# Norms of the opening spread over two attentions, and later stages reordered

**Profile.** How to read it: one execution, slowest core, us unless ns; L and a number is a source line. 1 busy time by engine, 2 the same in 40 slices (tenths; PEclk the granted TensorE clock), 3 DMA queues, 4 the chain that set the end, 5 groups by cost and what they waited for, 6 DMA issues and landing times. The chain is left out here.

```text
span 2687.9 us, 49848 instructions
## 1 busy us (share of the span) xinstructions
PE 2259.9 (84%) x18732; PEld 1740.7 (65%) x18732; DVE 1745.4 (65%) x3229; ACT 1092.4 (41%) x1712; POOL 643.9 (24%) x716
## 2 busy tenths in 40 slices
PE   0799989899989978999968888999888879887655
PEld 0666658755658856999955545888744447776633
DVE  6366665656655566787747775776477766676575
ACT  0344435344444343666614443343234431212454
POOL 2233331212211134142123331001012220001165
PEclk9999999899998897999979998999799998899877
DMA  2111110000001122666411100000000000001000
GB/s 79 46 71 70 70 48 13 13 9 8 8 5 46 44 87 79 216 223 214 148 48 32 31 24 4 4 9 9 19 8 15 15 10 3 2 2 49 1 12 20
DMA packets 41470, 121.95 MB, mean 45 GB/s; under 512 B 5913, under 2 KB 20912, under 8 KB 33009
## 3 DMA queue, kind: packets, MB, share of 16 engines
q1 hardware_dynamic: 32736, 76.19, 8.1%
q0 software_dynamic: 8592, 43.85, 4.8%
HBM read 90.91 MB, written 29.10 MB: 45 GB/s over the span
## 5 line engine op out<-in xcount | busy, mean ns | idle before, releaser
L616 DVE TENSOR_REDUCE a_top<-a_ps_unit 128x4 f32<-128x1024 f32 x128 | 157.0, 1226 | 187.0 <-PE a_ps_unit L758 186.4
L528 ACT ACTIVATE b_probs<-b_ps_unit 128x1024 f32<-128x1024 f32 x128 | 131.2, 1025 | 285.3 <-PE b_ps_unit L776 284.4
L528 ACT ACTIVATE a_probs<-a_ps_unit 128x1024 f32<-128x1024 f32 x128 | 131.7, 1029 | 245.6 <-PE a_ps_unit L780 245.6
L616 DVE TENSOR_REDUCE b_top<-b_ps_unit 128x4 f32<-128x1024 f32 x128 | 156.9, 1226 | 113.3 <-PE b_ps_unit L758 113.1
L776 PE MATMUL b_ps_unit<-b_qk 32*128 32x256 f32 x1024 | 94.0, 436 | 57.4 <-DVE b_top L616 37.1
L429 POOL TENSOR_TENSOR b_o_lo<-b_o_one,b_o_hi 128x256 fp32r<-128x256 f32 x64 | 46.6, 728 | 376.0 <-ACT b_o_hi L534 376.0
L429 POOL TENSOR_TENSOR a_o_lo<-a_o_one,a_o_hi 128x256 fp32r<-128x256 f32 x64 | 47.0, 734 | 326.9 <-ACT a_o_hi L534 326.9
L129 PE MATMUL experts_ps_h<-experts_x_t_hi,w_hi 128*128 128x256 f32 x368 | 108.3, 294 | 10.1 <-DVE experts_x_t_lo L2077 10.1
L637 DVE RECIPROCAL a_o_one<-a_ps_out 128x256 f32<-128x256 f32 x64 | 111.9, 1748 | 6.8 <-PE a_ps_out L814 5.7
L776 PE MATMUL a_ps_unit<-a_qk 32*128 32x256 f32 x1024 | 91.4, 425 | 28.7 <-DVE a_top L616 16.4
L758 PE MATMUL b_ps_unit<-b_qk 32*128 32x256 f32 x1024 | 94.4, 436 | 24.1 <-ACT b_probs L528 22.6
(11 more groups left out here) (529 smaller groups left out, 7626.4 us busy)
## 6 DMA issues: line engine op xcount, KB each, us to landing
regions<-a_zero SPq DMA_DIRECT2D x16, 1024.0 KB, 5.2
late_w_raw_up<-w_up SPq DMA_DIRECT2D x7, 1028.0 KB, 6.5
late_w_raw_down<-w_down SPq DMA_DIRECT2D x7, 1024.0 KB, 5.0
results<-experts_y_out SPq DMA_DIRECT2D x23, 256.0 KB, 4.1
x<-x SPq DMA_DIRECT2D x2, 2048.0 KB, 8.9
raw<-w_f SPq DMA_DIRECT2D x32, 128.0 KB, 2.2
raw<-w_tree SPq DMA_DIRECT2D x16, 256.0 KB, 2.8
raw<-w_swiglu SPq DMA_DIRECT2D x16, 240.5 KB, 2.7
```

What stands on the lines that cost most here:

```text
L528: act.activation(probs[t][:, :, :], ps_unit[:, :, S:2 * S], ACT.Exp, scale=scale).then_inc(exped.sem, 1)
L616: dve.tensor_reduce(top[:, i, :].rearrange("p (j r) -> p j r", r=32)[:, :, at_top], ps_unit[:, :, 0:S], AX.X, ALU.max).then_inc(maxed.sem, 1)
```

**Old kernel.**

| what | value |
|---|---|
| three runs | 2692.87, 2688.86, 2686.79 us |
| the profiled execution's own time | 2690.43 us |
| its span in the profile | 2687.9 us |
| PE busy | 2259.9 us (84%) |
| DVE busy | 1745.4 us (65%) |
| ACT busy | 1092.4 us (41%) |
| POOL busy | 643.9 us (24%) |
| mean granted clock of TensorE | 0.939 |

**Task.**

```python
def _layernorm(x, axis=-1, eps=1e-05):
    m = jnp.mean(x, axis=axis, keepdims=True)
    v = jnp.var(x, axis=axis, keepdims=True)
    return (x - m) / jnp.sqrt(v + eps)
...
# L0_xattn: _ln is the same norm with a gain and an offset
        x = _ln(xx, ln1_g, ln1_b)
        x = x + _mha(x, x, ..., causal=True)
        x = _ln(x, ln2_g, ln2_b)
        return x + _mha(x, ee, ..., causal=False)
...
    x = x + _L0_xattn_ref(_layernorm(x, axis=-1), ctx_512, ...)
    x = x + _L0_ffn_ref(_layernorm(x, axis=-1), ...)          # router and 8 experts
    x = x + _L1_xattn_ref(_layernorm(x, axis=-1), ctx_512, ...)
    x = x + _L1_ffn_ref(_layernorm(x, axis=-1), ...)          # trees
    x = x + _L2_xattn_ref(_layernorm(x, axis=-1), ctx_512, ctx_512, ...)
    x = x + _L2_ffn_ref(_layernorm(x, axis=-1), ...)          # swiglu: 8 routed units, 2 shared
    x = x + _L3_xattn_ref(_layernorm(x, axis=-1), ctx_512, ctx_512, ...)
    x = x + _L3_ffn_ref(_layernorm(x, axis=-1), ...)          # ternary weights, rounded inputs
```

**Patch.** The opening loads and norms only the first four tiles (two batches). The weights land in eight pieces in the space of x, and VectorE makes their low parts between the steps of the norm. The other twelve tiles go through the two norms, gain and offset inside attention a1, two batches ahead, on VectorE with GpSimd's power for the root. The context is normed batch by batch in attention a2. In `router`, GpSimd waits for a chunk's norm before it cuts weights, and one step is placed a unit earlier. In `swiglu`, x_in has two buffers, the loops are unrolled, the next chunk is prepared while the current one runs, the two shared units are summed one after the other, and TensorE waits for the stores by halves. In `ternary`, TensorE computes both products of the next tile before it transposes the last one, ScalarE rounds before it copies out, and VectorE adds into x one tile later.

```diff
+            def first_root(b, k):
+                pool.wait_ge(first_varied.sem, first_varied.at(b - 2, 4 * k + 3))
+                pool.tensor_tensor(first_rstd[:, :], first_spread[:, :], kit.power[:, 0:TB], ALU.pow
+                                   ).then_inc(first_rooted.sem, 1)
...
+                if entry and more and not last:
+                    first_root(b + 2, 0)
                 mask(pool, b, 1, 0)
                 mend(b, 0)
                 if not last:
                     low_kv(b + 1)
                     low_q(b + 1)
+                if entry and more and not last:
+                    first_root(b + 2, 1)
...
+            def first_statistics(b, k, src):
+                kit.apart(dve)
+                for i in range(TB):
+                    last = dve.bn_stats(first_stats[:, i, :], src[:, b * TB + i, :])
+                last.then_inc(first_varied.sem, 1)
+                dve.wait_ge(first_varied.sem, first_varied.at(b - 2, k + 1))
+                kit.apart(dve)
+                for i in range(TB):
+                    last = dve.bn_aggr(first_mean_var[:, i, :], first_stats[:, i, :])
+                last.then_inc(first_varied.sem, 1)
+                dve.wait_ge(first_varied.sem, first_varied.at(b - 2, k + 2))
+                dve.tensor_scalar(first_spread[:, :], first_mean_var[:, :, 1], EPS, None, ALU.add
+                                  ).then_inc(first_varied.sem, 1)
+            def first_norm(b):
+                dve.wait_ge(first_rooted.sem, first_rooted.at(b - 2, 1))
+                for i in range(TB):
+                    t = b * TB + i
+                    last = dve.tensor_scalar(kit.x1[:, t, :], kit.xo[:, t, :], first_mean_var[:, i, 0:1],
+                                             first_rstd[:, i:i + 1], ALU.subtract, ALU.mult)
+                last.then_inc(first_varied.sem, 1)
+                dve.wait_ge(first_varied.sem, first_varied.at(b - 2, 4))
+                first_statistics(b, 4, kit.x1)
+            def second_norm(b):
+                dve.wait_ge(first_rooted.sem, first_rooted.at(b - 2, 2))
+                for i in range(TB):
+                    x = kit.x1[:, b * TB + i, :]
+                    last = dve.scalar_tensor_tensor(x, x, first_mean_var[:, i, 0:1], rows["ln1_g"][:, :], ALU.subtract,
+                                                    ALU.mult)
+                last.then_inc(first_varied.sem, 1)
+                dve.wait_ge(first_varied.sem, first_varied.at(b - 2, 8))
+                for i in range(TB):
+                    x = kit.x1[:, b * TB + i, :]
+                    last = dve.scalar_tensor_tensor(x, x, first_rstd[:, i:i + 1], rows["ln1_b"][:, :], ALU.mult, ALU.add)
+                last.then_inc(first_varied.sem, 1)
+            def vary(b, fresh=False):
+                if fresh:
+                    dve.wait_ge(first_varied.sem, first_varied.at(b - 2, 9))
+                    kit.apart(dve)
                 if returns:
                     dve.wait_ge(returns.added.sem, returns.added.at(b, TOP * TB))
                     kit.apart(dve)
                 for i in range(TB):
                     tile = in_x[:, b * TB + i, :]
                     last = dve.bn_stats(stats[:, i, :], tile)
+                    if kv == "norm":
+                        last = dve.bn_stats(stats[:, TB + i, :], kit.ctx_n[:, b * TB + i, :])
                 last.then_inc(varied.sem, 1)
                 dve.wait_ge(varied.sem, varied.at(b, 1))
                 kit.apart(dve)
-                for i in range(TB):
+                for i in range(seen):
                     last = dve.bn_aggr(mean_var[:, i, :], stats[:, i, :])
                 last.then_inc(varied.sem, 1)
                 dve.wait_ge(varied.sem, varied.at(b, 2))
...
                 for i in range(TB):
                     last = dve.tensor_scalar(n_in[:, i, :], in_x[:, b * TB + i, :], mean_var[:, i, 0:1], rstd[:, i, :],
                                              ALU.subtract, ALU.mult)
-                if kv == "norm":
-                    last = dve.tensor_copy(ctx_now[:, :, :], kit.ctx_n[:, bass.ds(b * TB, TB), :])
+                    if kv == "norm":
+                        last = dve.tensor_scalar(ctx_now[:, i, :], kit.ctx_n[:, b * TB + i, :],
+                                                 mean_var[:, TB + i, 0:1], rstd[:, TB + i, :], ALU.subtract, ALU.mult)
                 last.then_inc(normed.sem, 1)
...
+                    if entry and ahead and m == 0:
+                        first_statistics(b + 2, 0, kit.xo)
+                    if entry and ahead and m == 1:
+                        first_norm(b + 2)
+                    if entry and ahead and m == 2:
+                        second_norm(b + 2)
                     if m == 2 and ahead:
                         back(b + 2)
                     if m == 3 and ahead:
-                        vary(b + 2)
+                        vary(b + 2, entry)
...
+            back(1)
+            vary(1)
             if rows:
                 dve.wait_ge(rows_in.sem, rows_in.at(0, len(rows)))
+            if entry:
+                rest_in = kit.counter("ctx_in")
+                dve.wait_ge(rest_in.sem, rest_in.at(0, 2))
             tops(0, 0, 0)
             tops(0, 0, 1)
             lower(0, 0)
-            back(1)
...
+                sp.dma_start(kit.xo[:, 0:seen, :], dram["x"][:, 0:seen, :]).then_inc(x_in.sem, 16)
+                for k in range(pieces):
+                    sp.dma_start(raw[:, piece(k)], dram["w_a1"][:, piece(k)]).then_inc(landed[k].sem, 16)
+                    if k == 3:
+                        sp.dma_start(gain[:, :], dram["rows"]["ln1_g"].broadcast_to([P, C])).then_inc(const_in.sem, 16)
+                        sp.dma_start(offset[:, :], dram["rows"]["ln1_b"].broadcast_to([P, C])).then_inc(const_in.sem, 16)
                 sp.dma_start(kit.ident[:, :], dram["ident"]).then_inc(const_in.sem, 16)
                 sp.dma_start(kit.tri[:, :, :], dram["tri"]).then_inc(const_in.sem, 16)
                 sp.dma_start(kit.cols[:, :], dram["cols"]).then_inc(const_in.sem, 16)
                 sp.dma_start(kit.lower[:, :, :], dram["lower"]).then_inc(const_in.sem, 16)
                 sp.dma_start(kit.steps[:, :], dram["steps"]).then_inc(const_in.sem, 16)
-                for n in range(1, weight_passes):
-                    fetch.load(sp, n)
+                sp.dma_start(kit.xo[:, seen:NT, :], dram["x"][:, seen:NT, :]).then_inc(rest_in.sem, 16)
+                sp.dma_start(kit.ctx_n[:, :, :], dram["ctx"]).then_inc(rest_in.sem, 16)
             @block.gpsimd
             def _(pool):
...
                 for j in range(4):
                     pool.memset(kit.first[32 * j:32 * j + 1, :].bitcast(F32), 1.0).then_inc(powered.sem, 1)
                     pool.wait_ge(powered.sem, powered.at(0, 5 + j))
...
+                for n, k in enumerate((3, 7)):
+                    pool.wait_ge(varied.sem, varied.at(0, k))
+                    pool.tensor_tensor(rstd[:, :], spread[:, :], kit.power[:, 0:seen], ALU.pow).then_inc(rooted.sem, 1)
             @block.scalar
             def _(act):
-                for n in range(weight_passes):
-                    fetch.cut_high(act, n)
+                for k in range(pieces):
+                    act.wait_ge(landed[k].sem, landed[k].at(0, 1))
+                    act.activation(kit.w_hi[:, piece(k)], raw[:, piece(k)], ACT.Identity
+                                   ).then_inc(high.sem, 1)
             @block.vector
             def _(dve):
-                def normalise(n, src, to):
-                    for t in range(NT):
+                def low(k):
+                    dve.wait_ge(high.sem, high.at(0, k + 1))
+                    dve.tensor_tensor(kit.w_lo[:, piece(k)], raw[:, piece(k)],
+                                      kit.w_hi[:, piece(k)].bitcast(F32), ALU.subtract).then_inc(low_done.sem, 1)
+                def vary(k, src):
+                    for t in range(seen):
                         last = dve.bn_stats(stats[:, t, :], src[:, t, :])
                     last.then_inc(varied.sem, 1)
-                    dve.wait_ge(varied.sem, varied.at(n, 1))
-                    kit.apart(dve)
-                    for t in range(NT):
+                    dve.wait_ge(varied.sem, varied.at(0, k + 1))
+                    for t in range(seen):
                         last = dve.bn_aggr(mean_var[:, t, :], stats[:, t, :])
                     last.then_inc(varied.sem, 1)
-                    dve.wait_ge(varied.sem, varied.at(n, 2))
+                    dve.wait_ge(varied.sem, varied.at(0, k + 2))
                     dve.tensor_scalar(spread[:, :], mean_var[:, :, 1], EPS, None, ALU.add).then_inc(varied.sem, 1)
...
                 dve.wait_ge(x_in.sem, x_in.at(0, 1))
-                normalise(0, kit.x, kit.x1)
-                dve.sem_inc(varied.sem, 1)
-                normalise(1, kit.x1, kit.x1)
+                vary(0, kit.xo)
+                for k in range(2):
+                    low(k)
```

(197 more changed lines are left out.)

133 lines of the change are left out of this document (43 added, 90 removed).

**Effect.** The kernel now needs 4.1% less time.

The changed kernel takes 2580.2 us (median of 4 runs, 2577.2 to 2582.5) against 2689.8 us for the kernel before (now the median of 4 runs): a ratio of 0.9592, 95% interval 0.9575 to 0.9608, so 109.6 us less.

What follows compares the result with a forecast made beforehand. The prediction took the opening as serial and bound by VectorE, and TensorE as the fuller engine in the first attention. Its terms, -53 + 9 + 2 - 15 - 12 = -69 us, gave 2620 us, range 2592 to 2650 us.

Steps and rivals of the forecast that it cites:

- The opening, forecast -53 us: Opening: with four tiles instead of 16 normed there, it ends near 23 us instead of near 76 us, 53 us saved.
- The norms in the first attention, forecast +9 us: First attention: the rest of the norm, moved into six batches at about 4 us of VectorE each, costs 9 us.
- the charge of 1.5 us a batch: First attention: norms stand in order between row maxima and the mask TensorE waits for, costing 1.5 us in each of six batches.
- the way by which the forecast saw the kernel slower: First attention: VectorE stalls on GpSimd's square roots, 12 us in each of six batches, kernel near 2710 us; slower had chance 0.02.
- The context in the second attention, forecast +2 us: Second attention: the context's norm, moved there, costs 2 us.
- Swiglu, forecast -15 us: Swiglu: more distance, a second x_in and stores by halves remove about 15 us of TensorE's 17.8 and 7.6 us waits.
- Ternary, forecast -12 us: Ternary: the next tile's up-product no longer stands behind TensorE's 37.2 us wait for GpSimd; a third, 12 us, is saved.
- The router, forecast nothing: Router: the change's two lines there were counted as nothing.

**Why the prediction was right in direction and wrong in size.**

**Main cause.** Two parts make most of the 109.6 us. The opening ends at 20.9 us instead of 76.4 us: with the old opening alone put back the kernel took 2625.1 us against 2580.2 us, 44.9 us more. The new swiglu takes 193.3 us instead of 230.4 us: with the old swiglu alone put back the kernel took 2610.6 us, 30.4 us more. Together that is 75 us in the kernel's time; in the traces the two stages, less the 5.3 us that the moved norms cost in the attentions, give 87 us of 109. The rest is told by the traces of the other stages alone, most of it ternary (9.2 us), the router (7.0 us) and two later attentions (10.9 us); ternary was not put back.

The forecast of 2620 us was a sum of stages, and it missed 2580.2 us by 40 us, below its range. By the traces swiglu gave 22 us more than its term, the norms in the first attention cost 7 us less, the router, counted as nothing, gave 7 us, and the two later attentions, which had no term, 11 us; the wide attention took 5 us back, and the other terms were off by 1 to 3 us each.

**The opening, forecast -53 us: right.** The trace shows -55.5 us, from rates of 16 tiles carried over to four.

**The norms in the first attention, forecast +9 us: too dear.** VectorE got the 4 us a batch that were forecast (26.4 us over six), but the stage grew by 2.1 us, and with the old opening it was 2.1 us shorter again. The step that failed is the charge of 1.5 us a batch: the norms stand in VectorE's order ahead of values that TensorE waits for, and the forecast took it that TensorE would wait for a part of them. It measured 0.35 us a batch. TensorE's waits for the masked values, new there, came to 5.0 us, while its waits for the exponentials fell from 9.7 to 4.1 us. VectorE did not stall on GpSimd's roots either, the way by which the forecast saw the kernel slower: it waited 0.8 us for roots in the whole stage. The context in the second attention, forecast +2 us, measured +3.2 us.

**Swiglu, forecast -15 us: the step that failed most.** The prediction took a part of TensorE's 25.4 us of waits and nothing else; it had no term for the products themselves. First, the waits fell by 22.9 us, to 2.5. Second, the same products ran in 188.8 us of TensorE busy time instead of 203.2 us, while the time at the low clock (1.2 GHz, half the full clock) fell from 39.7 to 11.1 us. With the old swiglu back both returned: 29.5 us idle, 201.8 us busy, 35.8 us at the low clock. Of this, 20.5 us came in six short drops, two at each of the three borders between chunks of rows. No trace with the new stage has a drop there, and with only the work across a border put back in its old order two came back. The extra busy time fits the clock: half of the 24.7 us more at 1.2 GHz is 12.4 us, against 13.0 us measured.

All these drops stand at waits: each began between 0.6 us before and 1.6 us after the end of one. The Trainium skill, TensorE: Matmul & The Clock Gate, section "HAM oscillation — how this bites in real kernels", tells of a loop whose few products are each time followed by a longer wait for a transfer, and in which the clock falls at every wait, so that the next products start cold. These traces agree in the place of the drops, but not in that every wait has one: a border has three waits of 1.5 to 3.3 us and two drops. That the waits bring the drops is borne out by throwaway products put into them: where these cut a wait from 2.05 to 1.21 us, four times, the drop behind it was gone. It was not shown for waits filled whole: the idle time fell by 11.6 us and the low clock by 7.7 us, and the kernel stayed at 2608.9 us, as the throwaway products took the time that the waits had taken.

Within swiglu, putting only the order at the chunk's border back cost 13.2 us of the stage (206.5 us) and 9.5 us of the kernel (2589.8 us). The rest of the stage's gain lies with what that run kept: the second x_in, the shared units summed one after the other, the stores by halves and the unrolled loops, which were not run apart. The waits that did not return point to the first two (2.80 us at each of three borders, and 2.05 us reduced to 0.61 us in each of four chunks).

**Ternary, forecast -12 us: near in number, by luck.** The trace shows -9.2 us, and six more traces of the new form 11 to 13 us. The forecast counted a third of TensorE's 37.2 us of waiting for GpSimd, because GpSimd and the buffer of hidden values stay as they are. But nearly all of that wait went, to 2.7 us; in its place TensorE waits 22.8 us for ScalarE's copy (3.8 us before) and 5.8 us for VectorE (0.2 us before). The next engines in the chain, which the forecast did not name, set what was left.

**The router, forecast nothing, without a reason given: missed 7.0 us.** VectorE's norm of a tile took 0.69 us in the median and up to 1.44 us while GpSimd cut weights beside it, in the kernel before as well as in the changed kernel without the line that makes GpSimd wait, and 0.41 us with GpSimd held until the norm is done. Each slow norm took about as long as the GpSimd instruction beside it: near 0.69 us beside copies of 0.61 to 0.68 us, near 1.43 us beside subtractions of 1.26 to 1.28 us. The Trainium skill, SBUF — State Buffer, section "SBUF: two separate sides", says that these two engines share a pair of ports, and that of GpSimd's instruction and certain forms of VectorE's the one that starts first has the pair for its whole length while the other waits; these lengths agree. Without that wait the stage took 133.8 us, so it gives 2.9 of the 7.0 us, and the kernel took 2579.8 us, no difference in time. The remaining 4.1 us, with the placing one unit earlier among their possible reasons, were not tried apart.

**Not forecast at all:** attentions b1 and b2 took 10.9 us less and the wide attention 5.0 us more, almost all of it TensorE busy time at another mean clock. The wide attention took 103.7 to 108.9 us in the seven traces of the changed kernel and its variants, where nothing of it differs, so its 5 us are within that spread. With the old order at the attentions' start put back, b1 and b2 took 299.7 and 293.3 us against 296.8 and 288.3 us, both outside the spread of the six traces with the new order, but the kernel took 2580.8 us: whether that order gains anything stays open.

**What to carry to other kernels.**

Where TensorE waits at a loop's border, count twice: the wait, and the products at the lower clock that the trace shows around it; compare TensorE's busy time for equal instruction counts. Work for an engine with a third or more of its time free may fit between the instructions of a TensorE-bound stage for a tenth of its length (26.4 us of VectorE for 2.1 us here), while in an opening with TensorE idle it delays all that follows. When a removed wait gives back little, look for the next wait in the same chain before looking elsewhere.

**What the hardware showed that was not expected.**

Unchanged stages differ between traces by more than the smaller changes under test: the wide attention by 5 us (17.1, or 29.6 to 31.7 us at the low clock), ternary in its new form by 3.7 us (128.1 to 131.8). A single trace therefore tells a stage's gain only down to about 5 us where the clock has a part in it, while the kernel's median over four runs repeats more closely (2579.8, 2580.2 and 2580.8 us in three nearly equal kernels).

In the opening GpSimd's power for the root took 1.42 us for 4 values a partition and 2.92 us for 16, so holding fewer tiles shortened that step too, though not in proportion.
